# A two-stage attention and expert kernel on eight cores: first batch normalised in halves, odd stored units as one float32 matmul, part of layer 1's low parts on GpSimd, and a new order

## The edit

In layer 3, an odd stored unit is no longer split: one float32 matmul takes the weighed `h2` and the unsplit weights. Its high copy (ScalarE) and low subtraction (VectorE, `stored_low_odd`) are gone; even ones keep three matmuls, with the low part on GpSimd. In layer 1, the low parts of odd units below 32 are taken on GpSimd (`low1_pool`): ScalarE first writes the relu to `h1_raw` and then copies it to `h1_hi`. The last chunk of batch 0 and the token norm of batch 0 go in two halves (`PIECES`, `NORMS`); one piece's refinement is done on VectorE. The refinement on VectorE has three instructions in place of four, the sum of w1 moves from VectorE to ScalarE, and some scalings are folded into other instructions. Units of a batch are ordered by half and then expert; routing weights are loaded in 16 halves; `OUT_SLOTS` is 3, not 4; the "busy" matmuls multiply zeros and wait for no load. All orders in `PLAN` are new: "busy" has fewer entries, and the rest keeps its number of steps but for what is listed here.

```diff
-OUT_SLOTS = 4
+OUT_SLOTS = 3
+PIECES = tuple((k, heads) for k in range(NCH) for heads in (((0, HEADS // 2), (HEADS // 2, HEADS)) if k == CPB - 1 else ((0, HEADS),)))
+ON_VECTOR = PIECES_OF[CPB - 1] - 1
+NORMS = tuple((b, tiles) for b in range(B) for tiles in (((0, TQ // 2), (TQ // 2, TQ)) if b == 0 else ((0, TQ),)))
...
-            return u // UPB, u % UPB // HALVES, u % HALVES
+            return u // UPB, u % E, u % UPB // E
+        def on_pool(u):
+            return u < STORE and u % 2 == 1
...
+        def newton_short(eng, link, v, y, t, out_, signal):
+            link(eng.tensor_tensor(t, y, y, ALU.mult))
+            link(eng.scalar_tensor_tensor(t, v, -0.5, t, ALU.mult, ALU.mult))
+            eng.scalar_tensor_tensor(out_, t, 1.5, y, ALU.add, ALU.mult).then_inc(signal, 1)
...
+                for j in range(HALVES):
+                    for e in range(E):
+                        sp.dma_start(w_buf[:, e, columns(j)], route_rows[e, columns(j)].unsqueeze(0).to_broadcast([P, BANK])
+                                     ).then_inc(route_loaded[j][e], 16)
...
+                    if s == "low1_pool":
+                        u = 2 * b + 1
+                        pool.wait_ge(h1_hi_ready, u + 1)
+                        pool.tensor_tensor(h1_lo[:, 1], h1_raw[:, pooled_low(u) % 2], h1_hi[:, 1].bitcast(F32),
+                                           ALU.subtract).then_inc(h1_lo_pool_ready, 1)
...
+                    if a % 2:
+                        pe.wait_ge(stored_weighed, a + 1)
+                        pe.matmul(z, wo_raw[:, e], h2[a][:], start=(e == 0), stop=(e == E - 1)).then_inc(stored_added, 1)
...
-                        act.activation(h1_hi[:, b % 2], z, ACT.Relu).then_inc(h1_hi_ready, 1)
+                        if on_pool(b):
+                            n = pooled_low(b)
+                            wait(act, h1_lo_pool_ready, n - 2)
+                            act.activation(h1_raw[:, n % 2], z, ACT.Relu).then_inc(h1_raw_ready, 1)
+                            act.wait_ge(h1_raw_ready, n)
+                            act.activation(h1_hi[:, b % 2], h1_raw[:, n % 2], ACT.Copy).then_inc(h1_hi_ready, 1)
+                        else:
+                            act.activation(h1_hi[:, b % 2], z, ACT.Relu).then_inc(h1_hi_ready, 1)
...
-                    if s == "stored_low_odd":
-                        a = 2 * b + 1
-                        dve.wait_ge(stored_hi_ready, a + 1)
-                        dve.tensor_tensor(stored_lo[a][:], h2[a][:], stored_hi[:, a % STORED_SLOTS].bitcast(F32),
-                                          ALU.subtract).then_inc(stored_lo_odd, 1)
```

More of the change, by code:

```diff
@@ L45 @@
 STATS_PARTS = 4
-ADDED = tuple((b, j) for b in (0, 2, 1, 3) for j in range(HALVES))
+PIECES = tuple((k, heads) for k in range(NCH) for heads in (((0, HEADS // 2), (HEADS // 2, HEADS)) if k == CPB - 1 else ((0, HEADS),)))
+PIECES_OF = tuple(sum(1 for k, _ in PIECES if k <= last) for last in range(NCH))
+ADDED = ((0, 0), (2, 0), (0, 1), (2, 1), (1, 0), (3, 0), (1, 1), (3, 1))
+SUMMED = (0, 2, 1, 3)
+ON_VECTOR = PIECES_OF[CPB - 1] - 1
+NORMS = tuple((b, tiles) for b in range(B) for tiles in (((0, TQ // 2), (TQ // 2, TQ)) if b == 0 else ((0, TQ),)))
+NORMS_OF = tuple(sum(1 for b, _ in NORMS if b <= last) for last in range(B))
 FIRST_OVER = STORE - 8
-TABLE = {"ident": P, "column_of": HD, "centre": P, "prm": 5 * 2 * E, "bq": FH, "se1": R, "wr": HD, "br": E, "se2": C}
+TABLE = {"column_of": HD, "ident": P, "centre": P, "prm": 5 * 2 * E, "bq": FH, "se1": R, "wr": HD, "br": E, "se2": C}
 TABLE_AT = dict(zip(TABLE, np.cumsum([0] + list(TABLE.values())).tolist()))
@@ L93 @@
[L93 to L105, removed]
@@ new lines @@
+    "sum": (27, 37, 48, 51, 52, 92, 116, 120, 125, 136, 137, 150, 156, 168, 169, 184, 185),
+    "wr_mean": (42,),
+    "proj": (57, 128, 159, 188),
+    "key_rows": (58, 130, 166, 198),
+    "weights_T": (59, 67, 82, 90),
+    "scores": (62, 131, 162, 193),
+    "se1": (78, 139, 170, 201),
+    "se2": (80, 140, 171, 203),
+    "attn_T": (85, 143, 174, 206),
+    "values": (88, 89, 145, 147, 179, 181, 208, 209),
+    "x1_T": (91, 101, 149, 151, 182, 187, 211, 212),
+    "xn_T": (100, 110, 157, 158, 190, 191, 219, 220),
@@ new lines @@
+    "logits": (106, 160, 194, 214),
[3 rows of a table added]
+    "logits_T": (109, 163, 196, 216),
[3 rows of a table added]
+    "route_T": (221,),
+    "bo_rows": (235,),
+    "layer3": (None,) * 32 + (239, 240, 241, 242, 250, 251, 257, 262, 265, 270, 271, 276, 277, 282, 283, 290, 303,
[3 rows of a table added]
+    "stats": (0, 1, 2, 3, 5, 6, 7, 8, 10, 11, 12, 13, 14, 16, 18, 20, 25, 27, 28, 32, 40, 41, 42, 44, 52, 54, 57, 58,
+        61, 62, 63, 64, 66, 68, 69, 70, 74, 75, 76, 78, 80, 84, 86, 89, 93, 95, 96, 97, 102, 103, 105, 107, 109, 110,
+        112, 115, 118, 119, 123, 129, 132, 133, 135, 136),
@@ new lines @@
+    "var": (4, 9, 15, 17, 21, 37, 47, 59, 65, 71, 79, 91, 101, 108, 117, 130, 137),
+    "prm_var": (19,),
+    "wr_centre": (22,),
+    "newton": (23,),
+    "centre": (24, 73, 111, 141),
+    "k_copy": (26, 77, 116, 143),
+    "low_weights": (29, 38, 50, 51),
+    "top": (30, 31, 82, 83, 120, 122, 146, 147),
+    "gate_sum": (33, 34, 85, 87, 124, 125, 150, 151),
+    "se_in": (35, 88, 126, 152),
+    "se_relu": (36, 90, 128, 153),
+    "gate": (39, 94, 131, 155),
+    "x1": (43, 46, 98, 99, 138, 139, 156, 157),
@@ new lines @@
+    "norm_t": (45, 49, 104, 142, 159),
+    "xn_low": (48, 56, 113, 114, 144, 145, 164, 165),
+    "logits_add": (53, 121, 148, 160),
[4 rows of a table added]
+    "route_shift": (161,),
+    "route_share": (162,),
+    "weigh": (None,) * 32 + (170, 171, 175, 176, 181, 182, 186, 190, 191, 198, 199, 204, 205, 210, 211, 215, 220, 224,
+        225, 229, 234, 235, 240, 241, 247, 248, 253, 255, 259, 261, 265, 266),
+    "low2": (None,) * 32 + (173, 174, 177, 178, 183, 184, 187, 192, 195, 200, 201, 206, 207, 212, 213, 216, 222, 226,
+        227, 230, 236, 237, 242, 243, 250, 252, 257, 258, 263, 264, 267, 268),
@@ new lines @@
+    "add_experts": (193, 194, 217, 218, 231, 245, 269, 270),
+    "root": (0, 1, 2, 3, 5, 16, 27, 35, 40, 45, 51, 58, 70, 76, 81, 89, 96),
+    "prm_root": (4,),
+    "w1_sum": (6,),
+    "scale_weights": (7, 10, 14, 19),
+    "q_copy": (8, 48, 79, 105),
+    "high_weights": (9, 13, 17, 20),
+    "exp": (11, 12, 53, 54, 83, 84, 111, 112),
+    "se_exp": (15, 59, 88, 117),
+    "attn_T_copy": (18, 61, 91, 120),
+    "x1_copy": (21, 26, 66, 68, 99, 103, 124, 126),
+    "root_t": (22, 25, 69, 101, 127),
@@ new lines @@
+    "xn_rest": (23, 29, 73, 104, 130),
+    "xn_copy": (24, 31, 77, 78, 106, 107, 136, 137),
+    "logits_copy": (28, 80, 110, 129),
[5 rows of a table added]
+    "high_wo": (116,),
+    "route_exp": (132,),
+    "route_copy": (134,),
+    "high2": (None,) * 32 + (148, 150, 154, 155, 157, 158, 162, 165, 166, 170, 171, 175, 176, 179, 180, 183, 189, 192,
+        193, 196, 201, 202, 206, 207, 211, 212, 215, 217, 219, 221, 223, 224),
+    "stored_high": (149, 152, 159, 161, 169, 174, 182, 184, 185, 187, 191, 195, 197, 200, 205, 222),
@@ new lines @@
+    "bo_copy": (151,),
+    "pick": (0, 1, 2, 3, None, 6, 9, 11, 13, 15, 17, 19, 22, 25, 26, 28, 30),
+    "params": (4,),
+    "params_w1": (5,),
+    "xn_first": (7, 8, 23, 32, 37),
+    "low1_pool": (10, 12, 14, 16, 18, 20, 21, 24, 27, 29, 31, 33, 35, 36, 38, 39),
+    "low_wo": (34,),
+    "weigh_stored": (40, 41, 42, 46, 47, 48, 49, 52, 55, 56, 58, 61, 62, 63, 64, 66, 67, 70, 71, 72, 74, 75, 77, 78,
+        80, 81, 83, 84, 86, 87, 89, 90),
+    "add_bo": (43, 53, 54, 59),
+    "stored_low_even": (44, 45, 50, 51, 57, 60, 65, 68, 69, 73, 76, 79, 82, 85, 88, 91),
+}
@@ L292, in build_program @@
         wo_lo = sb("wo_lo", [P, E, P], F32R)
-        s_o, sb_raw = scope()
-        wo_raw = sb_raw("wo_raw", [P, E, P])
-        s_o.close()
+        wo_raw = sb("wo_raw", [P, E, P])
         stored_hi = sb("stored_hi", [P, STORED_SLOTS, BANK], F32R)
@@ L335, in place, with pooled_low, wait_low @@
         def place(u):
-            return u // UPB, u % UPB // HALVES, u % HALVES
+            return u // UPB, u % E, u % UPB // E
+        def on_pool(u):
+            return u < STORE and u % 2 == 1
+        def pooled_low(u):
+            return sum(1 for v in range(u + 1) if on_pool(v))
+        def wait_low(eng, u):
+            if u >= 0:
+                signal, n = (h1_lo_pool_ready, pooled_low(u)) if on_pool(u) else (h1_lo_ready, u + 1 - pooled_low(u))
+                eng.wait_ge(signal, n)
         def columns(j):
@@ L418, in build_program @@
         h1_lo_ready = sem("h1_lo_ready")
+        h1_lo_pool_ready = sem("h1_lo_pool_ready")
+        h1_raw_ready = sem("h1_raw_ready")
         z2_full = sem("z2_full")
@@ L435, in build_program @@
         x_loaded = [sem(f"x_loaded{i}") for i in range(RING)]
+        x_rest_loaded = [sem(f"x_rest_loaded{i}") for i in range(RING)]
         w_T_loaded = [sem(f"w_T_loaded{n}") for n in range(2)]
```

(148 more changed lines are left out.)

217 lines of the change are left out of this document (90 added, 127 removed), and 37 rows, old and new, of the table PLAN.

## What the kernel has to compute

```python
# x: (4, 128, 32, 256); heads of 32 channels of F; E = 8 experts
x = x + conv(ln_c(x))            # attention over channels, gated
t = tokens(x)                    # (B, H*W, C)
t = t + ffn(ln_t(t))
def conv(x):
    xm = mean(x, T); q = xm @ Wq.T + bq; k = xm @ Wk.T
    w = softmax(q_h @ k_h.T * scale)          # (B, 8, C, C), per head
    y = w @ v_h                               # values: x itself
    s = sigmoid(relu(mean(y) @ W1.T) @ W2.T)
    return y * s
def ffn(x):
    w = softmax(mean(x, batch) @ Wr + br)     # routing, one weight per position and expert
    h = relu(bn1(x @ W1[e] + b1[e]))          # layer 1
    h = relu(bn2(h @ W2[e] + b2[e]))          # layer 2
    return sum_e (h @ Wo[e] + bo[e]) * w[:, e]   # layer 3
```

## Where the time went without the edit

| | before |
|---|---|
| measured time, median of 3 | 259.49 us |
| profiled execution: time / span of its slowest core | 261.52 / 259.6 us |
| PE busy | 233.8 us (90%), 1677 instructions |
| DVE busy | 207.6 us (80%) |
| ACT busy | 148.1 us (57%) |
| POOL busy | 118.7 us (46%) |
| chain that ended last | PE 63%, DVE 16%, ACT 7%, DMA 7%, issue 5% |

### Profiler output for the unedited kernel

How to read it: one execution, slowest core, us unless ns; L and a number is a source line. 1 busy time by engine, 2 the same in 40 slices (tenths; PEclk the granted TensorE clock), 3 DMA queues, 4 the chain that set the end, 5 groups by cost and what they waited for, 6 DMA issues and landing times.

```text
span 259.6 us, 5006 instructions; the slowest of 8 cores (253.4 to 259.6 us)
## 1 busy us (share of the span) xinstructions
PE 233.8 (90%) x1677; PEld 182.0 (70%) x1677; DVE 207.6 (80%) x536; ACT 148.1 (57%) x352; POOL 118.7 (46%) x171
## 2 busy tenths in 40 slices
PE   0399999999998988989989897999999898999994
PEld 0399999797867655858867464678787575777873
DVE  0586299999998999996696865479977899999695
ACT  1110554755685775663995884557756476456750
POOL 2164202352412207402203201799999997991420
PEclk9999999999999999997999999799999999999999
DMA  6999995095963500900200006930000011100004
GB/s 169 291 294 340 249 339 229 13 309 172 310 207 131 162 0 4 326 1 3 81 3 1 0 6 192 314 148 0 0 3 1 0 52 72 43 0 0 0 3 162
DMA packets 6609, 30.04 MB, mean 116 GB/s; under 512 B 744, under 2 KB 816, under 8 KB 4536
## 3 DMA queue, kind: packets, MB, share of 16 engines
q1 hardware_dynamic: 6584, 29.72, 35.3%
HBM read 27.58 MB, written 2.13 MB: 114 GB/s over the span
## 4 chain that ended last, share of the span: by engine, by line
PE 63%; DVE 16%; ACT 7%; DMA 7%; issue 5%; SPq 0%; DVEq 0%; ACTq 0%
PE ps L792 11%; PE ps L689 5%; PE ps L625 5%; PE ps L603 4%; PE ps L628 4%; PE ps L626 4%; PE ps L606 3%; PE ps L604 3%; DMA route_T<-route_rows 3%; DVE ps L1089 3%; PE ps L701 3%; DMA ring<-x_pos 3%; DVE h_lo L1077 3%; PE ps L658 2%; DVE h_lo L1096 2%
## 5 line engine op out<-in xcount | busy, mean ns | idle before, releaser
L953 DVE BATCH_NORM_STATS2 bn<-ring 128x6 f32<-128x256 f32 x128 | 45.0, 410 | 12.2 <-DMA ring<-x_pos 12.1
L578 POOL TENSOR_TENSOR h<-h,w_buf 128x512 f32<-128x512 f32 x32 | 44.6, 1420 | 12.0 <-DMA w_buf<-route_rows 12.0
L887 ACT ACTIVATE h_hi<-ps 128x512 fp32r<-128x512 f32 x64 | 38.1, 598 | 20.1 <-PE ps L628 10.1
L1077 DVE SCALAR_TENSOR_TENSOR h_lo<-ps,h_hi 128x512 fp32r<-128x512 f32 x64 | 43.3, 683 | 7.7 <-ACT h_hi L887 7.5
L458 POOL TENSOR_TENSOR newton<-var,guess 128x16 f32<-128x16 f32 x16 | 3.5, 222 | 62.0 <-ACT guess L807 61.8
L792 PE MATMUL ps<-table_sb 128*128 128x128 f32 x218 | 29.2, 292 | 1.4 <-DVE wr_centred L945 1.4
L625 PE MATMUL ps<-h_hi,w_hi 128*128 128x512 f32 x64 | 27.9, 436 | 2.7 <-ACT h L895 2.4
L895 ACT ACTIVATE h<-ps,prm 128x512 f32<-128x512 f32 x32 | 22.0, 689 | 13.7 <-PE ps L628 13.6
L792 PEld LDWEIGHTS ps<-table_sb 128*128 128x128 f32 x218 | 27.3, 204 | 2.7 <-issue 2.6
L603 PE MATMUL ps<-xn_hi,w_hi 128*128 128x512 f32 x64 | 27.9, 436 | 0.8 <-DVE h_lo L1077 0.7
L906 ACT ACTIVATE h_hi<-ps 128x512 fp32r<-128x512 f32 x32 | 19.1, 598 | 16.2 <-DVE ps L1089 13.4
(11 more groups left out here) (140 smaller groups left out, 462.2 us busy)
## 6 DMA issues: line engine op xcount, KB each, us to landing
ring<-x_pos SPq DMA_DIRECT2D x16, 1024.0 KB, 7.6
w_buf<-route_rows SPq DMA_DIRECT2D x8, 512.0 KB, 11.2
x<-x_chan SPq DMA_DIRECT2D x4, 512.0 KB, 9.3
x_own<-x_own_in SPq DMA_DIRECT2D x4, 512.0 KB, 11.2
out<-x SPq DMA_DIRECT2D x8, 256.0 KB, 2.0
w_T_sb<-w_T SPq DMA_DIRECT2D x2, 512.0 KB, 16.5
wqk_sb<-wqk_T SPq DMA_DIRECT2D x1, 512.0 KB, 18.2
wo_raw<-wo SPq DMA_DIRECT2D x1, 512.0 KB, 3.5
```

Source lines behind the costliest of these rows:

```text
L578: pool.tensor_tensor(h2[b][:], h2[b][:], w_buf[:, e, columns(j)], ALU.mult).then_inc(stored_weighed, 1)
L887: act.activation(h1_hi[:, b % 2], z, ACT.Relu).then_inc(h1_hi_ready, 1)
L953: op = dve.bn_stats(bn6[:, k % 2, h], chunk_view(k)[:, h].rearrange("p c j -> p (c j)"))
L1077: dve.scalar_tensor_tensor(h1_lo[:, b % 2], ps[:, bank1(b)], 0.0, h1_hi[:, b % 2].bitcast(F32), ALU.max, ALU.subtract).then_inc(h1_lo_read ...
```

## On the chip

The kernel now needs 3.6% less time.

The changed kernel takes 250.28 us (median of 4 runs, 249.54 to 250.88) against 259.98 us before on the same chip: a ratio of 0.9643, 95% interval 0.9602 to 0.9684, some 9.3 us faster. The profiled execution's slowest core spans 249.1 us, against 259.6 us.

What follows compares the result with a forecast made beforehand. The prediction took VectorE and, between its short stretches, ScalarE to set the pace by turns. From 259.5 us it took 6 us before 150 us and 3 us in the tail, giving 250.5 us; it predicted 250 us, range 241 to 258.

Steps and rivals of the forecast that it cites:

- the two terms: About 6 us gained before 150 us, and 3 us gained in the tail from 162 us to the end.
- The tail: From 162 us to the end, VectorE loses 18.4 us; some 2 to 3 us gained, float32 price taken off.
- one more from the order: In the tail, the fuller order by halves may add 1 us.
- The price of the float32 matmul: On TensorE after 162 us, float32 matmuls for odd stored units cost at most 0.30 x 16 = 4.8 us more.
- the 16 low parts of layer 1 leaving VectorE: Before 150 us, VectorE loses 11 us at 0.68 us each; only half counted, about 6 us gained.
- the early start of batch 0: Before 150 us, counted within the gain of about 6 us, with no size of its own.
- its way to the other side: ScalarE's double step and GpSimd's subtraction delay layer 2; with TensorE's 4.8 us, this gives 262 us; chance of slower 0.10.

## Review

### Why the prediction was right, and which of its steps was not

The predicted 250 us was met: 250.28 us measured, 3.6% below before. That it was met so closely is in part luck, since one of the two terms came out for another reason than the one given. The main cause is a pair of things that add: batch 0 enters the experts earlier (its first layer 1 matmul at 48.2 us, not 56.9 us), and the odd stored units no longer use VectorE in the tail, the stretch from the sending of the routing weights to the end. In the old order and with the old assignment of layer 1, 14 unread matmuls fewer on batch 0's path (a start 3 us earlier) and the single float32 matmul together gave a ratio of 0.9732, against 0.9643 for the whole change: three quarters of the gain. Alone they gave 0.9914 and 0.9852.

- **The tail was read rightly.** The prediction said that VectorE, at 19.12 of 20 us, held TensorE up after routing, and that dropping 18.4 us of subtractions there would bring 2 to 3 us net, with one more from the order. With the float32 matmul alone, in the old order, the tail fell from 108.0 to 105.1 us on the slowest core, and the waits of TensorE's matmuls for VectorE there fell from 3.2 to 0.2 us. The whole change has 105.2 us. TensorE is full in both from 180 to 220 us. The one more from the order did not come: in the median of the eight cores the tail takes 105.3 us before, 102.1 us with the float32 matmul alone and 103.8 us after.
- **The price of the float32 matmul was too high.** It was bounded by 0.99 us, from two such matmuls in four records and 1.98 us; there the last record counts with its whole 0.69 us and the other three with 0.43 us each. A float32 matmul measures 0.86 us on the chain, two times 0.43, so the 16 of them cost 16 x (0.86 - 0.69) = 2.7 us and not up to 4.8 us. The Trainium skill ("FP8 and Floating Point Precision", section TensorE Precision Notes) says that true FP32 takes 4 passes through the array; at 0.23 us a pass that is an estimate of 0.92 us, and the trace, with 0.86 us, is near it and decides.
- **The step that failed: that the 16 low parts of layer 1 leaving VectorE would bring the gain before routing.** The prediction took half of their 11 us as 6 us gained, with the early start of batch 0 counted in. Routing was sent 7.7 us earlier, near that in size, but not for that reason: the stretch from the first layer 1 matmul to routing took 94.2 us after and 93.6 us before (medians of the cores), so nothing was gained in it. The row that the prediction read for VectorE's 9.76 of 10 us, from 60 to 70 us, has TensorE at 10.00 of 10 us as well. With only this move made, in the old order, the kernel took 267.26 us, 6.9 us more than before: VectorE's busy time from 50 to 100 us fell from 47.23 to 41.51 us and TensorE's fell as well, from 47.08 to 44.80 us. What the prediction had as its way to the other side, ScalarE's second step and GpSimd's subtraction ahead of layer 2 (0.63 and 1.29 us, where VectorE took 0.68 us), fits this loss. Whether VectorE would have bounded that stretch without these new steps is not shown.
- **What stands in its place: the start of batch 0,** which the prediction only named in passing. With the halves of batch 0 made whole again, layer 1 began 5.3 us later, routing was sent 4.3 us later and the kernel took 254.86 us; the rest of the run was as long as before that edit. So the halves make more than half of the 8.7 us of earlier start; what made the others in the new order was not tested. In the kernel before, 24 records of unread matmuls held the last sums of batch 0 from 26.7 us, when their data were there, to 29.3 us; taking most of them out, with 4 matmuls further on, brought 0.9% by itself. A delay or a lead at batch 0 is passed on to routing in the old order and in the new. The kernel after has unread matmuls on this path still: on five of its eight cores the chain up to 48 us runs for more than a fifth through them. On its slowest core the chain runs instead, until 24.0 us, through a load of weights (`w_T_sb`).
- **Not settled: what the move to GpSimd is worth in the new order.** With the low parts back on VectorE in that order the kernel took 259.16 us, 8.9 us more, and again VectorE was not full (44.34 of 50 us from 50 to 100 us), though TensorE's weight loads waited 9.5 us for its low parts, against 2.3 us in the kernel after. The move costs 6.9 us in the old order and its reversal 8.9 us in the new one, so either edit may mostly measure an order that was laid for another assignment. The whole change gains 0.9% over the pair named above. That is a balance: making the halves whole alone costs 1.6%, so the order, the move and the other small edits together cost some 0.7% (an estimate from these ratios); the tail, in the medians 1.7 us longer than with the float32 matmul alone, is part of it. They weren't separated further.

### What to carry to other kernels

A high busy share is a bound only if its relief lets the next engine do more: test it with one edit in the old order, look whether the other engines' busy share in that stretch rises, and mind what new steps the relief itself puts on the path. In a pipeline that is fed batch by batch, follow the first batch's path and look for filler work that stands in a fixed order ahead of data that are ready; here a lead of 3 to 5 us there was kept nearly whole. Compare stretches between landmarks of the work, over all cores, and not only fixed windows of time. When an assignment and an instruction order were changed together, undoing one of them alone can overstate its worth.

### What the runs showed of the hardware

- One plain float32 matmul (128x128 by 512 columns) took 0.86 us of TensorE's chain against 0.69 us for three fp32r ones; where the split's other parts cost 1.15 us on VectorE and 0.63 us on ScalarE, the slower matmul was the cheaper way.
- VectorE's subtraction of two operands in SBUF (128x512) was slow while GpSimd worked. With the odd stored units of the changed kernel split again, the 16 of them took 0.69 to 1.98 us, 1.20 us in the mean: the four beside which GpSimd worked for at most 0.12 us took 0.69 us each, and the longest, of 1.98 us, had it at work throughout. In the kernel before, the two with GpSimd idle took 0.69 us, and the others up to 1.80 us. The instruction that reads one operand from PSUM (the low parts of layer 1) took 0.67 to 0.69 us in all 64 cases of the kernel before. At 0.69 us each, 16 would take 11 us, so some 7 us of the 18.4 us that left VectorE with the change were this slowing (an estimate).
- With TensorE idle for 4.8 us ahead of the first sums, the kernel after shows a mean granted clock of 0.66 from 10 to 20 us (1.00 is the upper level of 2.4 GHz, 0.50 the lower of 1.2 GHz). The 18 records of unread matmuls ahead of the second sums took 3.4 us there, where 24 took 2.9 us at full clock in the kernel before; what this cost the whole was not measured. After the routing wait the chain has matmuls at 0.43 us apart near 160 us, in place of 0.23 us, in both kernels, at a granted clock of 0.50. In the kernel before, the tail took 105.2 to 105.7 us on the four cores with a mean granted clock of 0.998 or more and 108.0 us on the slowest core, with 0.987.
